# Part of the expert tiles of a Mamba + mixture-of-experts block is run between the last sequence's steps, with the expert weights in the scan's buffers

## What was changed

The expert tiles leave their own program and become part of the first. A first table is worked out during the last sequence's scan from the counts of sequences 0 to 5, and takes only tiles that are full by then (41 of 71); a second one takes the other 30 at the end, from all counts. An order (`ORDER`) puts tiles 0 to 17 between the steps of the last sequence, in every engine's stream; the others follow in `later_tiles`. The buffers of the tiles are those of the scan: w2 of all experts lies in an arena with `w_in`, `dt`, `u`, `bx`, `hc`, `hp` and `zs`, and the weights are loaded as these come free. The rows, tokens and results have three buffers instead of four, the gates two, and the transposed rows, the w1 copy, the hidden layer and the two PSUM tiles `turn` and `down` one instead of two.

Cut to its core:

```diff
-RING = 4
+RING = 3
+EARLY_SEQS = B - 2
+EARLY = -(-(2 * EARLY_SEQS * L - NE * (ROWS - 1)) // ROWS)
...
+        arena = sb("arena", [P, NE * FF // P * DM])
+        taken = [0]
+
+        def shared(shape):
+
+            n = 1
+            for x in shape:
+                n *= x
+            at = taken[0]
+            taken[0] += n
+            return arena[:, at:at + n]
+
+        w_in = shared([FT, 2 * DI]).rearrange("p (k n) -> p k n", k=FT)
+        dt = shared([JT, L]).rearrange("p (j l) -> p j l", j=JT)
+        u = shared([JT, L]).rearrange("p (j l) -> p j l", j=JT)
+        bx = shared([NBX, 2, L]).rearrange("p (k a l) -> p k a l", k=NBX, a=2)
+        hc = shared([NHC, 2, L]).rearrange("p (k a l) -> p k a l", k=NHC, a=2)
+        hp = shared([NHP, 2, L]).rearrange("p (k a l) -> p k a l", k=NHP, a=2)
+        zs = shared([JT, L]).rearrange("p (j l) -> p j l", j=JT)
+        assert taken[0] == NE * FF // P * DM
...
+        w1_all = keep["wide"][:, :].rearrange("p (e n) -> p e n", e=NE)
+        w2_all = arena[:, :].rearrange("p (e n) -> p e n", e=NE)
+        rows = [sb(f"rows{i}", [P, RW]) for i in range(RING)]
+        result = [w_dt_all[:, 0:DM], w_dt_all[:, DM:2 * DM], sb("result2", [P, DM])]
+        tokens = [sb(f"tokens{i}", [P, 2], U32) for i in range(RING)]
+        rows_t = sb("rows_t", [P, FT, ROWS])
+        gates_of = [x_dbl_all[:, k * DM:(k + 1) * DM] for k in range(2)]
+        w1_now = xs[:, :, :].rearrange("p j l -> p (j l)")
+        hidden_now = h_t[:, :, :].rearrange("p f l -> p (f l)").rearrange("p (m r) -> p m r", m=MT)
+        b2_all = yg[:, :, :].rearrange("p j l -> p (j l)").rearrange("p (e n) -> p e n", e=NE)
         flat_c = c_bc[:, :, :].rearrange("p n l -> p (n l)")
         pad_rows = flat_c[:, 0:ROWS // P * RW].rearrange("p (k n) -> p k n", k=ROWS // P)
         pad_no = flat_c[:, 1024:1026]
...
+        up = [ss[c // 2][:, c % 2, :] for c in range(4)]
+        turn, down = ysum, fp
...
+        ORDER = (("y", B - 1), ("turn3", B - 2), ("gate", B - 2), 0, ("rank", B - 2), ("out", B - 1), ("sum1", B - 1), 1, ("square1", B - 1), 2,
+                 ("move", B - 2), ("n1", B - 1), 3, ("hidden2", B - 1), ("f1a", B - 1), 4, ("f1b", B - 1), 5, ("f2", B - 1), 6, ("sum2", B - 1), 7,
+                 ("square2", B - 1), 8, ("n2", B - 1), 9, ("residual", B - 1), 10, ("sum3", B - 1), 11, ("square3", B - 1), 12, ("n3", B - 1), 13,
+                 ("shift3", B - 1), 14, ("turn3", B - 1), 15, ("gate", B - 1), 16, ("rank", B - 1), 17, ("table", B - 1))
+        DRAIN_TILES = sum(isinstance(item, int) for item in ORDER)
...
+            for item in ORDER:
+                if isinstance(item, int):
+                    tile(item)
+                else:
+                    for step in drain.get(item[0], ()):
+                        step(item[1])
...
+        def later_tiles(engine, tile):
+
+            for m in range(DRAIN_TILES, EARLY):
+                tile(m)
+            rounds = (NTILE - EARLY - 2 * RING) // (2 * RING)
+            first = NTILE - RING - 2 * RING * rounds
+            for m in range(EARLY, first):
+                tile(m)
+            with engine.Fori(0, rounds) as g:
+                for c in range(2 * RING):
+                    tile(2 * RING * g + first + c, first + c, 2 * g, 3 * g)
+            for m in range(NTILE - RING, NTILE):
+                tile(m)
+
...
+            def load_early():
+                sp.wait_ge(zin_full, JT * B)
+                for e in range(NE):
+                    sp.dma_start(b1_all[:, e, :], t["b1"][e, :, :]).then_inc(expert_in[e], 16)
+                load_w2(0)
+
+            def load_experts():
+
+                for e in range(NE // 2):
+                    sp.wait_ge(bx_ready, PAIRS * (B - 1) + (JT - 1) * DS // 2 + 2 * (e + 1))
+                    load_w1(e)
+                sp.wait_ge(y_summed, UNITS * B)
                 sp.wait_ge(hc_ready, len(VECTOR_PAIRS) * B)
                 sp.wait_ge(hp_ready, len(POOL_PAIRS) * B)
+                for e in range(1, NE - 1):
+                    load_w2(e)
+                sp.wait_ge(expert_in[0], 48)
+                sp.sem_inc(experts_ready, 1)
+                for e in range(NE // 2, NE):
+                    load_w1(e)
+                sp.wait_ge(out_full, 2 * B)
                 for e in range(NE):
-                    sp.dma_start(keep["wide"][:, e * FT * FF:(e + 1) * FT * FF].rearrange("p (k n) -> p k n", k=FT),
-                                 t["w1"][e, :, :].rearrange("(k p) n -> p k n", p=P)).then_inc(expert_in[e], 16)
+                    sp.dma_start(b2_all[:, e, :], t["b2"][e:e + 1, :].to_broadcast([P, DM])).then_inc(b2_in, 16)
+                load_w2(NE - 1)
+                for e in range(1, NE):
+                    sp.wait_ge(expert_in[e], 48)
+                    sp.sem_inc(experts_ready, 1)
...
+                    gates={20: [first_only(store_rows)], 30: [last_only(load_early)]}, back={13: [load_res]}, tail={2: [store_x1]}, scan=lambda s, n: None, drain={"y": [store_x1_of_last], "out": [load_res], "residual": [store_x1]}, scans_over=load_experts)
...
+            def load_rows(m, at=None, g3=0, g2=0):
+                r, i, _, _ = numbers(m, at, g3, g2)
+                if isinstance(m, int) and m == EARLY:
+                    pool.wait_ge(tab_ready, 2)
+                    pool.wait_ge(padded, 16 * NE)
+                row = pool.value_load(keep["tab"][0:1, bass.ds(m, 1)], min_val=0, max_val=IDLE_ROW)
+                if not isinstance(m, int) or m >= RING:
+                    wait_apart(pool, rows_t_ready, m - RING + 1, tab_ready)
+                nc.gpsimd.dma_start(rows[r][:, :], d["region"][bass.ds(row, ROWS), :]).then_inc(rows_in[r], 16)
+
+            def load_gates(m, at=None, g3=0, g2=0):
+                r, _, par, _ = numbers(m, at, g3, g2)
+                if not isinstance(m, int) or m >= 2:
+                    wait_apart(pool, result_ready, m - 1, tab_ready)
+                wait_apart(pool, rows_t_ready, m + 1, tab_ready)
+                nc.gpsimd.indirect_dma_start(gates_of[par], None, d["gate_rows"],
+                                             bass.IndirectOffsetOnAxis(tokens[r][:, 1:2], 0)).then_inc(gates_in[par], 16)
+
+            def add_rows(m, at=None, g3=0, g2=0):
+                r, _, _, _ = numbers(m, at, g3, g2)
+                if isinstance(m, int) and m == 0:
+                    pool.wait_ge(x1_stored, 16 * EARLY_SEQS)
+                if isinstance(m, int) and m == EARLY:
+                    pool.wait_ge(x1_stored, 16 * B)
+                wait_apart(pool, result_ready, m + 1, tab_ready)
+                wait_apart(pool, added, 16 * m, tab_ready)
+                nc.gpsimd.indirect_dma_start(d["out_rows"], bass.IndirectOffsetOnAxis(tokens[r][:, 0:1], 0),
+                                             result[r][:, :], None, compute_op=ALU.add).then_inc(added, 16)
+
+            def first_rows():
+                pool.wait_ge(tab_ready, 1)
+                pool.wait_ge(scattered, 16 * 2 * TT * EARLY_SEQS)
+                for m in range(RING - 1):
+                    load_rows(m)
+
+            def tile(m, at=None, g3=0, g2=0):
+                at = m if at is None else at
+                if exists(m + RING - 1):
+                    load_rows(m + RING - 1, at + RING - 1, g3, g2)
+                if isinstance(m, int) and m == 0:
+                    load_gates(0)
+                if exists(m + 1):
+                    load_gates(m + 1, at + 1, g3, g2)
+                if not isinstance(m, int) or m > 0:
+                    add_rows(m - 1, at - 1, g3, g2)
...
+            def relu(m, at=None, g3=0, g2=0):
+                act.wait_ge(w1_ready, m + 1)
+                wait(act, down_full, m)
...
+            def up_product(m):
+                pe.wait_ge(rows_t_ready, m + 1)
+                pe.wait_ge(w1_ready, m + 1)
+                for c in range(4):
+                    wait(pe, hidden_ready, 4 * m - 4 + c + 1)
+                    for k in (2 * c, 2 * c + 1):
+                        for f in range(FT):
+                            last = nc.tensor.matmul(up[c][:, (k % 2) * ROWS:(k % 2 + 1) * ROWS],
+                                                    w1_now[:, f * FF + k * P:f * FF + (k + 1) * P], rows_t[:, f, :],
+                                                    start=(f == 0), stop=(f == FT - 1))
+                    last.then_inc(up_full, 1)
+
+            def down_product(m):
+                e = expert_of(pe, m)
+                pe.wait_ge(experts_ready, e + 1)
+                wait(pe, biased, m)
+                for k in range(MT):
+                    if k % 2 == 0:
+                        pe.wait_ge(hidden_ready, 4 * m + k // 2 + 1)
+                    last = nc.tensor.matmul(down[:, 0:DM], hidden_now[:, k, :],
+                                            w2_all[:, bass.ds(e, 1), k * DM:(k + 1) * DM].rearrange("p o n -> p (o n)"),
+                                            start=(k == 0), stop=(k == MT - 1))
```

(216 more changed lines are left out.)

242 lines of the change are left out of this document (16 added, 226 removed).

## The program it belongs to

```python
h = _layernorm(x) * (1 + ca) + sa
x = x + ga * _L0_attn_ref(h, ...)                 # Mamba, FFN and norms
h = _layernorm(x) * (1 + cb) + sb
probs = softmax(h @ gate_w + gate_b); idx = top_k(probs, 2); mask = one_hot(idx).sum(1) > 0
h1 = relu(einsum('th,ehf->etf', h, w1) + b1[:, None, :])     # 256 -> 1024
out = einsum('eth,te->th', einsum('etf,efh->eth', h1, w2) + b2[:, None, :], mask)
x = x + gb * out
```

## The kernel as it stood

| what | value |
|---|---|
| median of 3 runs | 1742.81 us (1742.15 to 1748.39) |
| the profiled execution, its own time | 1750.1 us |
| its span in the profile | 1748.5 us |
| busy share TensorE / VectorE / ScalarE / GpSimd | 85% / 68% / 55% / 70% |
| matmul busy, 1090 to 1140 us | 33.09 of 50 us |
| matmul busy, 1140 to 1220 us | 13.57 + 1.97 + 4.65 + 1.31 of 80 us |
| VectorE and GpSimd busy, 230 to 1090 us | 782.80 and 758.16 of 860 us |

### Its profile

How to read it: one execution, slowest core, us unless ns; L and a number is a source line. 1 busy time by engine, 2 the same in 40 slices (tenths; PEclk the granted TensorE clock), 3 DMA queues, 4 the chain that set the end, 5 groups by cost and what they waited for, 6 DMA issues and landing times. The chain is left out here.

```text
span 1748.5 us, 23395 instructions
## 1 busy us (share of the span) xinstructions
PE 1485.0 (85%) x6230; PEld 965.3 (55%) x6231; DVE 1190.8 (68%) x1425; ACT 960.2 (55%) x2355; POOL 1231.9 (70%) x742
## 2 busy tenths in 40 slices
PE   4678988998997898888898897642999999999997
PEld 2223443543443543534434444422999999999996
DVE  2899898999999799799899898303333333333332
ACT  4556768668668678577677677330333333333332
POOL 0787888799899799799799799332455555555553
PEclk9799898899899799899899898875999999999998
DMA  5403203302302301400500500604623222222222
GB/s 163 166 0 129 102 1 138 110 19 118 130 19 120 123 24 69 174 24 18 224 24 0 230 19 6 241 24 139 191 56 54 54 54 54 54 54 54 54 54 37
DMA packets 63478, 145.35 MB, mean 83 GB/s; under 512 B 11717, under 2 KB 43870, under 8 KB 55094
## 3 DMA queue, kind: packets, MB, share of 16 engines
q1 hardware_dynamic: 43302, 108.20, 16.5%
q0 software_dynamic: 20112, 36.46, 9.8%
HBM read 121.85 MB, written 23.84 MB: 83 GB/s over the span
## 5 line engine op out<-in xcount | busy, mean ns | idle before, releaser
L582 POOL TENSOR_TENSOR bx<-u,wide 128x1024 f32<-128x1024 f32 x256 | 599.0, 2357 | 32.4 <-DVE ss L1272 17.7
L1272 DVE TENSOR_TENSOR_SCAN ss<-ss,bx 128x1024 f32<-128x1024 f32 x208 | 476.1, 2289 | 35.4 <-POOL bx L582 21.1
L1067 PE MATMUL ysum<-hc,ident 128*128 128x512 f32 x832 | 432.7, 651 | 68.7 <-DVE hc L1287 44.3
L1528 ACT ACTIVATE hidden<-up,b 128x128 f32<-128x128 f32 x568 | 177.3, 363 | 374.7 <-PE up L1554 374.7
L1067 PEld LDWEIGHTS ysum<-hc,ident 128*128 128x128 f32 x832 | 161.1, 205 | 286.4 <-issue 185.8
L1497 POOL DMA_INDIRECT out<-result,tokens x71 | 164.6, 2319 | 198.1 <-DVE result L1618 191.1
L871 ACT ACTIVATE ss<-dt,a_neg 128x512 f32<-128x512 f32 x256 | 176.0, 688 | 221.1 <-DVE hc L1287 200.7
L1554 PEld LDWEIGHTS up<-rows_t,w 128*128 128x128 f32 x2272 | 267.0, 193 | 4.7 <-DVE tokens L1595 1.1
L1554 PE MATMUL up<-rows_t,w 128*128 128x128 f32 x2272 | 267.5, 276 | 0.7 <-DVE tokens L1595 0.7
L1287 DVE TENSOR_TENSOR hc<-ss,wide 128x1024 f32<-128x1024 f32 x208 | 253.7, 1220 | 11.8 <-PE ysum L1067 3.0
L1568 PE MATMUL down<-w_all,hidden 128*128 x1136 | 256.9, 379 | 0.0
(11 more groups left out here) (177 smaller groups left out, 1805.1 us busy)
## 6 DMA issues: line engine op xcount, KB each, us to landing
wide<-bc SPq DMA_DIRECT2D x64, 1024.0 KB, 8.6
rows<-region POOLq DMA_DIRECT2D x71, 129.0 KB, 3.5
wide<-in_w SPq DMA_DIRECT2D x8, 1024.0 KB, 12.8
w_all<-in_w SPq DMA_DIRECT2D x8, 1024.0 KB, 6.3
f<-in_x SPq DMA_DIRECT2D x8, 512.0 KB, 11.3
x<-in_x SPq DMA_DIRECT2D x8, 512.0 KB, 3.4
mod_row<-mod_rows SPq DMA_DIRECT2D x8, 512.0 KB, 4.3
out<-x SPq DMA_DIRECT2D x8, 512.0 KB, 12.1
```

Of the source, the lines that this page charges most:

```text
L582: nc.gpsimd.tensor_tensor(bx[:, q % NBX, :, :], u[:, j, :].unsqueeze(1).to_broadcast([P, 2, L]), b_bc[:, st:st + 2, :], ALU.mult).then_inc ...
L1067: nc.tensor.matmul(ysum[:, :], ident[:, :], state, start=(st == 0), stop=(st == DS - 1)).then_inc(y_summed, 1)
L1272: nc.vector.tensor_tensor_scan(flat(states), flat(decays), flat(bx[:, q % NBX, :, :]), 0.0, ALU.mult, ALU.add).then_inc(scan_done, 1)
L1528: last = nc.scalar.activation(hidden[par][:, m, :], up[c][:, (m % 2) * ROWS:(m % 2 + 1) * ROWS], ACT.Relu, bias=b1[par][:, m:m + 1])
```

## On the chip

The kernel now needs 1.7% less time.

The changed kernel takes 1714.68 us (median of 4 runs, 1713.98 to 1716.58) against 1745.01 us for the kernel before, measured beside it: ratio 0.9827, 95% interval 0.9804 to 0.985, so 30 us faster. In a second set of runs on another occasion it took 1713.68 us against 1749.47 us (ratio 0.9783, 0.9752 to 0.9813), 36 us faster.

The account below looks back on a forecast made before the run. It took a nearly idle 116 us stretch, then 71 TensorE-bound tiles of 7.25 us. Added costs of 77 us replace the 116, gaining 39, less 2 for later tiles: 37 us, so 1706 us, range 1682 to 1738.

Parts of the forecast that it names:

- 116 by its reading: From the scans' end (about 1103 us) to the first tile (1219.35 us): 116 us, TensorE mostly idle, to be removed.
- 13 us from the scans' end to the first tile: Added cost before the first tile: gating of sequence 6 and the first weight copy, about 13 us.
- 27 us for the steps' own matmuls: Added cost in the stretch with 18 tiles: the steps' own matmuls, about 27 us, estimated from busy times.
- 30 us of stalls: Added cost, about 30 us: bias loads queued behind 10 MB of weights, scatters on GpSimd, second table on VectorE.
- 7 us for the first table in the scans: Added cost, about 7 us, because the first table sits in VectorE's full scan stage.
- A slower steady tile, 7.3 us: The 53 later tiles: loop from tokens through gather and add takes 7.3 us against 7.25; 2 us added in all.
- the other side 8.1 us: Strongest opposite case: loop through GpSimd takes 8.1 us, 45 us lost over 53 tiles, about 1750 us; slower had 0.10.

## Looking back

### Why the prediction was right

The forecast was 37 us less. By the medians the kernel takes 30 us less (1745.01 to 1714.68 us), and 36 us less in a second set of runs (1749.47 to 1713.68 us); the traces, from the same point in the last scan to the twentieth tile, show 36.5 us less.

- *What gains.* The main cause is that expert tiles no longer wait for the last sequence: between the scans' end and the first tile the kernel before had 114 us, the changed one has 13.7. Two things in the change shorten what these 114 us cost, and they are of like size. The first is the seam: with the tiles left behind the steps, but tables, rows and weights early and in one program, the first tile came 87 us after the scans' end instead of 114, so 27 us were only the table, the second program's start and its loads. The second is the filling: tiles between the steps instead of behind them took another 25 us off. Both together are 52 us. Against them stand 11 us that the first table adds to the scans, and about 5 us (140.02 to 144.59 us from tile 0 to tile 19, the twentieth) that the second table costs between the tiles when they run behind the steps. The prediction took these 114 us (116 by its reading) as one stretch in which steps wait for each other. It did not say that half of the gain is a seam.
- *13 us from the scans' end to the first tile, for the gating of a sequence and the first weight copy*: 13.7 us, but in part for another reason. VectorE was done with its part of the gating that stands ahead of the copy at 1122.7 us and then waited 5.55 us for SyncE's signal that the first expert's weights are there. SyncE gives that signal only behind its requests for w2 of six other experts, from 1116.43 to 1128.06 us. The wait took 4.7 to 5.6 us in the traces of four further runs; no run gives the signal earlier.
- *27 us for the steps' own matmuls*: 28.7 us, summed from TensorE's timeline between tile 0 and tile 19.
- *30 us of stalls*: 193.1 us from tile 0 to tile 19 less 19 tiles of 7.245 us and the 28.7 us are 26.7 us. TensorE is idle for 18.4 us of them; 6.4 us more are three groups of products that take 5.7 to 6.0 us instead of 3.6 to 3.7, the first behind the wait for tile 0 and the others behind the two waits below, at a granted clock of 0.61 to 0.66. The size was right, one reason was not. The biases were not held up behind 10 MB of weights: their requests start at 1150.80 us, as soon as the output projection has left their buffer (its last matmuls start at 1150.16 us), and the eight issues and the landing keep TensorE idle for 5.57 us in tile 1. The longest stall, 7.22 us in tile 18, ends with a load of rows that stood behind GpSimd's eight scatters, as forecast. Both waits in TensorE's timeline:

```profile
1160.13 5.97 PE L1277 MATMUL fp<-arena,h_t 128*128 x16 [5.57 <-issue]
...
1316.73 0.69 PE L1255 MATMUL ysum<-ident,rows 128*128 128x128 f32 x2 [7.22 <-DMA rows<-region]
```

- *7 us for the first table in the scans*: 10.9 us. This term was mis-sized. The prediction's reason was only that the table sits in VectorE's full stage; no wait is in it. But the first of the table's 25 small operations, a subtraction of 8 numbers with both operands in SBUF, took 6.70 us, until GpSimd's products had ended. With one operand in PSUM it took 0.16 us, and the scans ended 6.25 us sooner.
- *A slower steady tile, 7.3 us, and as the other side 8.1 us, by the loop from a tile's tokens to the gather, the add and its landing*: the tile stayed at 7.245 us. The 4.8 us for the add's landing were read in a kernel in which most adds start beside VectorE's copy of w1. In the new order the add is issued behind the gather, after that copy; it takes 1.6 us to issue instead of 2.3 on average, and lands in 3.9 us. The loop needs 6.2 us and hides behind TensorE.

That the terms add up so well is partly luck: the table cost 4 us more, stalls and steady tile 5 us less, and 5 us of the 13 were a wait that was not in the forecast.

### What to carry to other kernels

Before work is moved into an idle stretch, split the stretch: what is a seam (a table, a program's start, loads requested too late) goes away by asking earlier, with no interleaving at all; only the rest needs filling. Here that was 27 and 25 us. And a few tiny operations put into a stage in which two engines are full are not priced by their lengths alone: look at what can hold each of them up. Here one waited 6.70 us for GpSimd's products and no longer did with one of its two operands in PSUM, so where GpSimd is busy it is worth trying to give VectorE at most one operand in SBUF.

### What the runs showed of the hardware

- A VectorE operation of 8 elements with two operands in SBUF waited through three GpSimd products in a row, 6.70 us; with one operand in PSUM it took 0.16 us beside the same products. The Trainium skill, "SBUF — State Buffer", section "SBUF: two separate sides", says that VectorE operations with two SBUF inputs and GpSimd operations that read SBUF exclude each other through a shared port pair, and that the one that starts first has it for the whole instruction. The trace agrees, and shows that the waiting operation did not get its turn between GpSimd's back-to-back instructions (6.68 to 6.74 us in the traces of all four runs with both operands in SBUF).
- The same indirect add took 2.63 us where VectorE's 128x2048 copy had started just ahead of it, and 1.66 us where the add had started first, both in the kernel before (start us, us, engine):

```profile
1499.09 1.23 DVE L1606 COPY w<-wide 128x2048 f32 x1
1499.18 2.63 POOL L1497 DMA_INDIRECT out<-result,tokens  x1 [2.71 <-DVE result L1618]
...
1506.43 1.66 POOL L1497 DMA_INDIRECT out<-result,tokens  x1 [2.69 <-DVE result L1618]
...
1506.73 1.23 DVE L1606 COPY w<-wide 128x2048 f32 x1
```

  The Trainium skill, "SBUF — State Buffer", section "SBUF: two separate sides", says in its box on DMAs issued by GpSimd that such a copy keeps GpSimd from writing the descriptors until it ends. These rows fit it; no run here takes the copy away alone.
